# Norm transpositions moved to score banks, the last norms' affine step moved to GpSimd, one iteration's projections moved by three slots, and values issued before the fourth score

### What does this kernel compute?

```python
def ref(x):                                   # cut to what matters
    xn = layernorm(x)
    q, k, v = (xn @ Wq.T + bq, xn @ Wk.T + bk, xn @ Wv.T + bv)      # 16 heads of 8
    x = x + (softmax(q k^T / sqrt(8)) v) @ Wo.T + bo
    nodes = {-1: layernorm(x)}
    for c in range(6):                                              # 8 heads of 16
        q = ew[c,0] * (nodes[c-1] @ We[eq] + be[eq])
        k = ew[c,1] * (nodes[snode] @ We[ek] + be[ek])
        v = ew[c,2] * (nodes[vnode] @ We[ev] + be[ev])
        nodes[c] = act_w[c] * mha(q, k, v, Wq[c], Wk[c], Wv[c], Wo[c]) + q
    return x + layernorm(nodes[5], eps=1e-6) * ln_g + ln_b
```

### What was edited?

The token-order turns `t1` and `t2` no longer write all eight 128x128 transposes into one ring region at one slot; they are done in two halves of four, at two neighbouring slots, each into one score bank, which ScalarE copies out as 128x512. VectorE's statistics wait for a half at a time. The gain, the shift and the residual of the three output batches, three operations on 128x1024, go from VectorE (slots 27, 28 and 29) to GpSimd, behind its normalisation. In iteration 9 the projections of k, q1 and q stand three slots later. In slots without maxima the product with the values is issued ahead of the slot's fourth score instead of behind it.

```diff
@@ -153,13 +153,17 @@
 
     if g == G0 + 1:
         return [use for use, slot in AT_START if n == slot]
-    at = [("k", AT_K)] * has_proj(g) + [("q1", AT_Q1)] * has_q1(g) + [("q", AT_Q)] * has_proj(g) + [("v", AT_V)] * has_max(g)
+    late = 3 * (g == ATTN_STEPS + 1)
+    at = [("k", AT_K + late)] * has_proj(g) + [("q1", AT_Q1 + late)] * has_q1(g) + [("q", AT_Q + late)] * has_proj(g) + [("v", AT_V)] * has_max(g)
     apart = int(paired(g) and paired(g + 1))
     return [(kind, half) for kind, slot in at for half in range(2) if n == slot + half * apart]
 
 
 def preparations(g, n):
 
+    turns = [("t1", n - AT_T1)] * (tail(g) != "" and 0 <= n - AT_T1 < 2) + [("t2", n - AT_T2)] * (tail(g) == "mid" and 0 <= n - AT_T2 < 2)
+    if turns:
+        return turns
     if g == G0 + 1:
         in_x = [(kind, b, half) for b in range(1, B) for kind in ("x_t", "xhat_t") for half in range(2)]
         return [("wo", n - AT_START_WO)] * (0 <= n - AT_START_WO < 3) + in_x[n - AT_START_X:][:1] * (n >= AT_START_X)
@@ -181,10 +185,6 @@
     out = []
     if n == AT_OUT and has_out(g):
         out.append(("out", 0))
-    if n == AT_T1 and tail(g):
-        out.append(("t1", 0))
-    if n == AT_T2 and tail(g) == "mid":
-        out.append(("t2", 0))
     return out
 
 
@@ -754,7 +754,7 @@
                     aug_loads(g, 0)
                 if tail(g) == "mid":
                     b = (g - 1) // 2 if pair is None else pair + (g - 1) // 2
-                    evacuated(sp, g, pair, ("t1", 0))
+                    sc_emptied(sp, g, pair, ("t1", 1))
                     sp.dma_start(x1_tok[b], xtok[:, :, :]).then_inc(s["tok_stored"], 16)
                 if g == G0 + 1:
                     sc_emptied(sp, g, pair, ("wo", 2))
@@ -783,7 +783,7 @@
                 if g == STEPS - 1:
                     sp.dma_start(end_x, x1_tok[B - 1]).then_inc(s["end_in"], 16)
                 if tail(g) == "mid":
-                    evacuated(sp, g, pair, ("t2", 0))
+                    sc_emptied(sp, g, pair, ("t2", 1))
                     sp.dma_start(xt[b + 4], rest2).then_inc(s["xt_stored"], 16)
                     hold(sp, s["xt_stored"], value("mid", g, pair, 16, 16))
                     hold(sp, s["tok_stored"], value("mid", g, pair, 16, 16))
@@ -850,6 +850,14 @@
                     src = (x_in if kind == "x_t" else x_norm)[i]
                     for k in range(4):
                         last = pe.transpose(bank[:, 128 * k:128 * k + 128], src[:, 4 * use[2] + k, :], ident[:, :])
+                elif kind in ("t1", "t2"):
+                    if kind == "t1":
+                        evacuated(pe, g, pair, ("out", 0))
+                    else:
+                        pe.wait_ge(s["xhat_done"], value("tail", g, pair, 1))
+                    for k in range(4):
+                        src = node_t[:, 512 * i + 128 * k:512 * i + 128 * k + 128] if kind == "t1" else xhat[:, 4 * i + k, :]
+                        last = pe.transpose(bank[:, 128 * k:128 * k + 128], src, ident[:, :])
                 elif kind == "wo":
                     if i == 0:
                         pe.wait_ge(s["wo_in"], 48)
@@ -905,24 +913,12 @@
                 last.then_inc(s["scores_ready"], 1)
 
             def chore(g, pair, use):
-                kind, hg = use
-                if kind == "out":
-                    pe.wait_ge(s["loaded"], value("loads", g + 1, pair))
-                    pe.wait_ge(s["ctx_done"], value("out", g, pair, 1))
-                    region = claim(pe, g, pair, use)
-                    for half in range(2):
-                        last = pe.matmul(region[:, half, :], w_o[:, 0:D], ctx_t[:, (g - 1) % 2, 0, 512 * half:512 * half + 512], start=True, stop=True)
-                    last.then_inc(s["ring_full"], 1)
-                else:
-                    if kind == "t1":
-                        evacuated(pe, g, pair, ("out", 0))
-                    else:
-                        pe.wait_ge(s["xhat_done"], value("tail", g, pair, 1))
-                    region = claim(pe, g, pair, use)
-                    for k in range(NB):
-                        src = node_t[:, 128 * k:128 * k + 128] if kind == "t1" else xhat[:, k, :]
-                        last = pe.transpose(region[:, k // 4, 128 * (k % 4):128 * (k % 4) + 128], src, ident[:, :])
-                    last.then_inc(s["ring_full"], 1)
+                pe.wait_ge(s["loaded"], value("loads", g + 1, pair))
+                pe.wait_ge(s["ctx_done"], value("out", g, pair, 1))
+                region = claim(pe, g, pair, use)
+                for half in range(2):
+                    last = pe.matmul(region[:, half, :], w_o[:, 0:D], ctx_t[:, (g - 1) % 2, 0, 512 * half:512 * half + 512], start=True, stop=True)
+                last.then_inc(s["ring_full"], 1)
 
             def score(g, pair, n, j):
 
@@ -995,7 +991,7 @@
                     if n == AT_END_T[q]:
                         if q == 0:
                             evacuated(pe, STEPS - 1, None, ("out", 0))
-                            evacuated(pe, STEPS - 1, None, ("t1", 0))
+                            evacuated(pe, STEPS - 1, None, ("max", 2 * (SLOTS - LEAD) - 1))
                         end_turn(q)
                 if n == AT_END_B:
                     end_back(0)
@@ -1030,12 +1026,16 @@
                                 max_scores(g, pair, 2 * n + half, k)
                             continue
                         for k in range(2):
+                            if (half, k) == (1, 1) and not has_max_at(g, n):
+                                for t in pv_slots(g, n):
+                                    pv(g, pair, t)
                             if has_b(g):
                                 score(g, pair, n, 2 * half + k)
                             if has_max_at(g, n):
                                 max_scores(g, pair, 2 * n + half, k)
-                    for t in pv_slots(g, n):
-                        pv(g, pair, t)
+                    if has_max_at(g, n):
+                        for t in pv_slots(g, n):
+                            pv(g, pair, t)
 
             def aug_value(g, pair):
 
@@ -1109,6 +1109,9 @@
                 if kind in ("x_t", "xhat_t"):
                     dst = (x_turned if kind == "x_t" else xhat_turned)[i]
                     last = act.activation(dst[:, 512 * use[2]:512 * use[2] + 512], bank, ACT.Copy)
+                elif kind in ("t1", "t2"):
+                    dst = xtok[:, :, :].rearrange("p k d -> p (k d)") if kind == "t1" else rest_t[:, :]
+                    last = act.activation(dst[:, 512 * i:512 * i + 512], bank, ACT.Copy)
                 elif kind == "wo":
                     if i == 0:
                         last = act.activation(wo_t, bank[:, 0:D], ACT.Copy)
@@ -1124,14 +1127,6 @@
                     act.activation(q1[:, 2 * D:4 * D], bank[:, 0:2 * D], ACT.Copy)
                     last = act.activation(node_cols[:, 2:5:2], bank[:, 2 * D:2 * D + 2], ACT.Copy)
                 last.then_inc(s["exp_done"], 1)
-
-            def chore(g, pair, use):
-                if use[0] == "t1":
-                    region, free = filled(act, g, pair, use)
-                    act.activation(xtok[:, :, :].rearrange("p k d -> p (k d)"), flat(region), ACT.Copy).then_inc(free, 1)
-                elif use[0] == "t2":
-                    region, free = filled(act, g, pair, use)
-                    act.activation(rest_t[:, :], flat(region), ACT.Copy).then_inc(free, 1)
 
             def maximum_row(g, pair, use):
                 bank = sc_filled(act, g, pair, use)
@@ -1166,8 +1161,6 @@
                             projected(g, pair, use)
                         for use in preparations(g, n):
                             prepared(g, pair, use)
-                    for use in chores(g, n):
-                        chore(g, pair, use)
 
             def projected(g, pair, use):
                 kind, half = use
@@ -1306,6 +1299,22 @@
                 for k in range(NB):
                     last = pool.tensor_scalar(xhat[:, k, :], xtok[:, k, :], mv[:, k, 0:1], rstd[:, k:k + 1], ALU.subtract, ALU.mult)
                 last.then_inc(s["xhat_done"], 1)
+                if tail(g) == "last":
+                    finish(g, pair)
+
+            def finish(g, pair):
+
+                def row(t):
+                    return t[:, :].rearrange("p (o d) -> p o d", o=1).broadcast_to([128, NB, D])
+
+                pool.wait_ge(s["xhat_done"], value("tail", g, pair, 1))
+                pool.tensor_tensor(xhat[:, :, :], xhat[:, :, :], row(gain), ALU.mult).then_inc(s["final_step"], 1)
+                pool.wait_ge(s["final_step"], value("last", g, pair, 1, 3))
+                pool.tensor_tensor(xhat[:, :, :], xhat[:, :, :], row(shift), ALU.add).then_inc(s["final_step"], 1)
+                pool.wait_ge(s["final_step"], value("last", g, pair, 2, 3))
+                pool.wait_ge(s["x1_loaded"], value("last", g, pair, 16, 16))
```

(19 more changed lines are left out.)

### What did one profiled run look like?

One profiled execution on the slowest core, in us unless ns is written; L12 is line 12 of the kernel. 1 busy time (PEld: TensorE's weight loads), 2 busy tenths in 40 slices (PEclk: granted clock), 3 DMA queues, 4 the chain that ended last, 5 costly groups with the idle time before them and its releaser, 6 DMA issues.

```text
span 3088.2 us, 85255 instructions
## 1 busy us (share of the span) xinstructions
PE 2994.8 (97%) x36592; PEld 1191.4 (39%) x36592; DVE 2533.3 (82%) x2357; ACT 2392.9 (77%) x4655; POOL 833.5 (27%) x759
## 2 busy tenths in 40 slices
PE   6999999999999999999999999999999999999997
PEld 2222222222334444444444444444444444444432
DVE  6888888888778888888888888888888888887882
ACT  2688888888777778777777777787777877777777
POOL 6231324324123231223221222321232312232212
PEclk6799999999999999999999999999999999999999
DMA  3323322234433434433434333444334344334301
GB/s 103 98 63 82 81 73 75 57 103 107 101 92 91 96 93 107 98 95 82 107 91 117 92 97 86 100 97 110 89 86 102 95 107 93 96 86 103 75 25 37
DMA packets 165488, 277.05 MB, mean 90 GB/s; under 512 B 40699, under 2 KB 72315, under 8 KB 164966
## 3 DMA queue, kind: packets, MB, share of 16 engines
q1 hardware_dynamic: 164006, 270.42, 35.4%
q10 hardware_dynamic: 1104, 1.18, 0.1%
HBM read 185.93 MB, written 85.95 MB: 88 GB/s over the span
## 4 chain that ended last, share of the span: by engine, by line
PE 88%; ACT 5%; DVE 4%; issue 1%; DMA 1%; POOL 1%; SPq 0%; ACTq 0%; POOLq 0%; DVEq 0%
PE acc L965 28%; PE sc L933 27%; PE ring L945 23%; PE sc L904 5%; ACT probs L1162 4%; DVE mx L1503 3%; PE sc L900 2%; PE ring L914 2%; ACT ctx_t L1209 0%; POOL xhat L1307 0%; PE ring L924 0%; PE sc L852 0%; DMA res_sb<-resid 0%; PE sc L882 0%; DVE node_t L1445 0%
## 5 line engine op out<-in xcount | busy, mean ns | idle before, releaser
L1503 DVE TENSOR_REDUCE mx<-ring 128x1 f32<-128x1024 f32 x2048 | 2428.4, 1220 | 465.4 <-PE ring L945 455.5
L1162 ACT ACTIVATE probs<-sc 128x512 f32<-128x512 f32 x4096 | 2150.6, 603 | 520.5 <-PE sc L933 515.6
L945 PE MATMUL ring<-k_aug,q_aug 96*32 96x512 bf16 (+1 forms) x13312 | 1559.2, 382 | 28.7 <-DVE mx L1503 14.9
L933 PE MATMUL sc<-q_aug,k_aug 99*32 99x512 bf16 (+1 forms) x13312 | 1533.2, 380 | 33.7 <-ACT probs L1162 24.9
L965 PE MATMUL acc<-probs,v_sb 128*32 128x512 f32 x8192 | 1073.4, 595 | 4.0 <-ACT ctx_t L1209 3.9
L933 PEld LDWEIGHTS sc<-q_aug,k_aug 99*32 99x32 bf16 (+1 forms) x13312 | 420.3, 95 | 910.9 <-ACT probs L1162 527.3
L945 PEld LDWEIGHTS ring<-k_aug,q_aug 96*32 96x32 bf16 (+1 forms) x13312 | 416.9, 96 | 534.5 <-DVE mx L1503 258.7
L480 POOL CAST msp<-mx 128x32 bf16<-128x32 f32 x64 | 13.4, 210 | 1263.8 <-DVE mx L1503 1263.8
L965 PEld LDWEIGHTS acc<-probs,v_sb 128*32 128x32 f32 x8192 | 237.8, 109 | 227.6 <-issue 83.5
L480 POOL CAST ksp<-k 128x1024 bf16<-128x1024 f32 (+1 forms) x31 | 32.1, 1035 | 821.9 <-ACT k L1183 821.6
L1279 POOL TENSOR_TENSOR ctx_t<-ctx_t,rden_b 128x2048 f32<-128x2048 f32 x31 | 141.4, 4560 | 45.7 <-DMA rden_b<-rdens 45.7
(11 more groups left out here) (144 smaller groups left out, 927.5 us busy)
## 6 DMA issues: line engine op xcount, KB each, us to landing
k_aug<-parts_k SPq DMA_DIRECT2D x288, 128.0 KB
q_aug<-parts_q SPq DMA_DIRECT2D x288, 128.0 KB
parts_k<-ksp SPq DMA_DIRECT2D x24, 768.0 KB, 4.5
parts_q<-qsp SPq DMA_DIRECT2D x24, 768.0 KB, 3.6
res_sb<-resid SPq DMA_DIRECT2D x32, 512.0 KB, 6.8
xv<-xt SPq DMA_DIRECT2D x31, 512.0 KB, 5.4
rden_b<-rdens SPq DMA_DIRECT2D x248, 64.0 KB, 2.3
xk<-xt SPq DMA_DIRECT2D x30, 512.0 KB, 3.5
```

The costliest lines, as they stand in the source:

```text
L933: last = pe.matmul(bank[m, :], k_aug[rows, g % 2, h, 128 * kc + m.start:128 * kc + m.stop], q_aug[rows, g % 2, h, 512 * qh:512 * qh + 512] ...
L945: last = pe.matmul(region[m, half, :], q_aug[rows, par, h, 128 * qb + m.start:128 * qb + m.stop], k_aug[rows, par, h, 512 * half:512 * hal ...
L1162: act.activation(probs[:, n % PRING, score_head(g, n, j), :], bank, ACT.Exp).then_inc(s["exp_done"], 1)
L1503: dve.tensor_reduce(mx[:, at // 16, at % 16 // 2, h:h + 1], region, AX.XY, ALU.max).then_inc(free, 1)
```

### What were the times without the change?

| what | before |
| --- | --- |
| time, median of 3 runs | 3087.85 us (3085.39 to 3089.03) |
| the profiled execution: time; span | 3089.97 us; 3088.2 us |
| mean granted TensorE clock | 0.985 |
| busy, share of the span: TensorE, VectorE, ScalarE, GpSimd | 97%, 82%, 77%, 27% |
| the chain that ended last, by engine | TensorE 88%, ScalarE 5%, VectorE 4% |
| reduction of one maximum tile (VectorE, 2048 times) | 1220 ns |
| exponential of one score tile (ScalarE, 4096 times) | 603 ns |
| a GpSimd operation on 128x1024 f32 (the context's sum) | 2362 ns |

### What happened to the run time?

Run time stayed within half a per cent, down by 0.47%.

The changed kernel takes 3076.39 us, the median of 7 runs (3074.72 to 3076.64); the kernel before, beside it, 3088.11 us (7 runs). The ratio is 0.9953, with a 95% interval of 0.9944 to 0.9963: faster by 11 to 17 us. The profiled execution after has a span of 3073.9 us, 14.2 us less than before; it took 3076.39 us itself, the one before 3089.97 us, 1.9 us above its median.

A forecast was written before the change was run, and what follows sets the result against it. TensorE, busy 97% of the span, was taken to bound the kernel. Gains of 2.6, 5, 5 and 1.5 us less 1 us made 13 us (0.43%), so 3074.5 us was predicted, between 3068.5 and 3082.

The forecast's parts named there:

- the sum: Whole kernel: the four gains less what was taken off make 13 us, 0.43%.
- the turns: Seven first and four second turns: halves in score banks leave the ring alone, winning 5 us of copy and maxima waits.
- the 1 us taken off: Deduction of 1 us: iteration 9's maximum row may wait at slot 9, and added score banks may make short waits.
- eleven iterations: The change was said to touch eleven of the thirty-odd iterations.
- The reading that only waits can be won: Whole kernel: TensorE is busy 97% of the span, so the change can win only where TensorE now waits.
- The last norms: Iterations 29 and 30: three VectorE operations cost TensorE 2.6 us each; GpSimd takes them at about 2.4 us, winning 5 us.
- Iteration 9: Its projection waits 2.6 us for loads; three slots later they have landed, winning 2.6 us.
- The values: Last iteration: values before the fourth score split gaps at closing transpositions, open others after context copies and output product; net 1.5 us.
- The risks: Iteration 9's later split delays maximum row, context and output; GpSimd slows VectorE's maxima: loses about 15 us, 3090 us; slower 0.04.

### Why was the prediction right, and which of its terms were mis-sized?

The forecast was 3074.5 us, within 3068.5 to 3082; measured were 3076.39 us against 3088.11, faster by 0.47% with an interval of 0.37% to 0.56%. The main cause is that VectorE was freed of the three operations on gain, shift and residual in each of iterations 29 and 30, where its two reductions already fill 2.36 us of a slot of 2.61 us: with these operations put back alone, the two iterations were longer by 3.19 and 3.17 us, and the kernel took 3081.15 us (the kernel before, beside it, 3090.4). The second is the later place of iteration 9's projections, 4.3 us between the traces of before and after. The turns in halves gave 2.6 us outside the last iteration, and the last iteration itself is 2.4 us shorter.

That the sum came so near is partly luck. Its terms were 2.6, 5, 5 and 1.5 us less 1 us, 13 us together; three of them were too small by 0.8 to 1.7 us each, the turns were too large even with the 1 us taken off, and a loss of 1.7 us at the kernel's end was not in it. The forecast also counts eleven iterations that the change touches; they are eight (2, 4, 6, 8, 9 and 29 to 31), and no term rests on it.

**The reading that only waits can be won was right in the main.** TensorE is busy 97% in both kernels. In the 19 iterations that the change leaves alone the traces differ by 0.6 us out of 1784. The exception is iteration 9, where 1.7 us of the gain were not waiting but work at a lower clock.

**The last norms, forecast at 5 us, gave 6.4.** The mechanism was the one named: VectorE's work, not its place in the order. With the three operations on VectorE two slots later, when GpSimd had long ended the normalisation that they need, they still cost 0.96, 0.79 and 0.79 us in their slots; the wait for GpSimd was only 0.6 us of the 3.15 in each iteration. The forecast took the sum of the waits, 2.6 us an iteration, and the slots lost 3.1: TensorE's slots were 4.17, 3.40 and 3.40 us long instead of 2.61. The difference is in how a wait is counted, as TensorE's timeline before shows at the first of them:

```profile
2883.78 0.41 PE L945 MATMUL ring<-k_aug,q_aug 96*32 96x512 bf16 x4
2884.00 0.41 PE L933 MATMUL sc<-q_aug,k_aug 99*32 99x512 bf16 x4
2885.77 0.40 PE L945 MATMUL ring<-k_aug,q_aug 96*32 96x512 bf16 x4 [1.36 <-DVE mx L1503]
```

Undisturbed, the next group of matmuls starts 0.22 us after this one; the wait counts only from the end of its record, 0.41 us after its start. So some 0.19 us more than the wait is lost each time, three times in an iteration. The length of a slot against an ordinary one is the better measure.

GpSimd paid 2.38 us for each operation, as forecast, and TensorE lost nothing by it: VectorE's reductions beside them took 1218 ns, as elsewhere (1217). The Trainium skill, "SBUF — State Buffer", section "SBUF: two separate sides", says that VectorE and GpSimd exclude each other at a shared pair of ports only where VectorE's operation has two inputs in SBUF or a mode with two ports. The traces agree on both sides: reductions of one PSUM tile are not slowed, and in the last iteration of the kernel before the multiplication by the gain, with two SBUF inputs, took 3.38 us instead of 1.22 when it started beside an addition on GpSimd (the timeline of VectorE, then that of GpSimd):

```profile
3054.02 3.38 DVE L1434 TENSOR_TENSOR xhat<-xhat,gain 128x1024 f32<-128x1024 f32 x1 [8.78 <-POOL xhat L1307]
```

```profile
3053.95 2.37 POOL L1346 TENSOR_TENSOR q<-q,shift 128x1024 f32<-128x1024 f32 x1
```

The changed kernel pays this once: in the last iteration an operation of VectorE on 128x1, also with two SBUF inputs, took 1.17 us beside GpSimd's addition of the residual, where it took 0.15 before. It is off TensorE's path: with the three operations back on VectorE that iteration was as long up to its last product, within 0.03 us.

**Iteration 9, forecast at 2.6 us, gave 4.3.** This term was the wait of its first projection that the trace of the kernel before lists for the loads, and after the shift by three slots the loads did land in time. What was missed is that TensorE's clock falls behind that wait. In the kernel before, the windows ahead of and behind the first projection at 923.2 us show a clock of 1.00, then 0.64 on average:

```profile
920.00:923.20 3.20, 0.66 (x13) 0.11 (x4) 1.68 (x2) 1.57 (x3) 0.00 (x0) 1.00 1.10 138
923.20:927.50 4.30, 4.29 (x24) 1.36 (x28) 0.00 (x0) 2.06 (x4) 0.73 (x1) 0.64 1.09 140
```

By the microsecond, the clock was 1.00 until 924, 0.71 on average from 924 to 925, 0.50 from 925 to 927 and 1.00 again from 928 us: the lower of its two levels, 1.2 of 2.4 GHz, after 2.56 us in which TensorE had no work. Most of the projection and the scores behind it ran at half speed. Work lost so, 4.30 us at 0.64 and the next 2.50 us at 0.94, comes to 1.7 us, and with the wait it makes up the 4.3. With the shift alone undone, the wait was 2.21 us, the projection took 3.51 us instead of 1.98, and the two iterations 3.8 us more. With one slot of delay instead of three there was no wait, the clock stayed at 1.00 while the same loads ran (DMA share 1.10 from 920 to 924 us), the projection took its 1.98 us, and all of the gain was kept; so it was not the loads that slowed TensorE. The Trainium skill, "TensorE: Matmul & The Clock Gate", section "HAM oscillation — how this bites in real kernels", describes this: a wait for a DMA lets the clock fall, and the work behind the wait starts at half rate. The trace agrees in the fall but not in its moment: the projection began at 923.2 us at the full clock, and the fall came over a microsecond later. Single times can't show this part: with the shift undone 4 runs had a median of 3077.38 us, and they lie 5.4 us apart.

**The turns, forecast at 5 us, gave 2.6 outside the last iteration.** These are the transpositions to token order and back, now in halves through score banks. The forecast gave them the waits for the two copies, 2.2 and 1.3 us, and by that, of its 5 us, 1.5 us of the waits for the maxima, and took off 1 us for new waits in the score banks. The waits that it counted did go: those for the copies entirely, and those for the maxima fell by 7.0 us, of which 5.2 were the last norms', so 1.8 were the turns'. The term that was too small is the price of the score banks. TensorE's waits for these banks between 320 and 785 us, from iteration 2 into 7, are before

```profile
PE sc L933 <- ACT probs L1162: 11.1, 43, 0.3
```

and after

```profile
PE sc L929 <- ACT probs L1157: 16.8, 59, 0.6
```

In these iterations ScalarE, which empties the score banks, already held TensorE up, and the halves added 5.7 us of such waits where 1 us was taken off. With the turns whole in the ring again, these waits were 11.1 us as before; iterations 2, 4 and 6 were longer by 0.1, 0.4 and 0.7 us, and iteration 5 was 0.3 us shorter. Iterations 8, 29 and 30, where no new waits came, were longer by 0.75, 0.4 and 0.5 us. The sums of the waits do not add up to the 2.6 us; the lengths of the slots do.

**The values, forecast at 1.5 us net, gave 2.3.** With the product with the values behind the fourth score again, the last iteration was 2.3 us longer up to its last product. The signs were right: each slot with a closing transposition (those that finish the last batch) gains 0.51 us, and the two slots after ScalarE's copies of the context lose 0.43 us. What was left out is that each ordinary slot is 0.06 us shorter (2.18 instead of 2.24), and that no new gap opens after the output product.

**The risks did not come.** The maximum row of iteration 9 did not wait for the later split, and GpSimd did not slow VectorE's reductions. What the forecast had not named is the closing stretch, the work behind the last iteration's last product: it took 15.2 us instead of 13.5, because the clock stood at 0.53 in its last output product, 3.6 us long instead of 2.1. With the three operations back on VectorE it took 13.5 us, and with them on VectorE two slots later 15.1, so their place does not decide it, and it is not counted as part of the change; what sets it stays open. The four parts, 6.4, 4.3, 2.6 and 2.4 us, add up to 15.7 us without it and to 14.0 with it, and the span fell by 14.2. The parts interact a little: a whole turn in the last iteration costs 1.0 us beside the new place of the values, and 0.1 us beside the old one.

### What carries over to other kernels?

Where an engine off the critical path fills all but a quarter microsecond of each slot, an extra operation on it costs the slot most of its length (0.79 to 0.96 of 1.22 us here), in both places that were tried; an idle engine may do it at half the speed and still win. Price such an operation by the length of the slots that it disturbs, not by the sum of the waits, and look at the granted clock behind every wait of the matrix engine, for the clock's fall may cost a good part of the wait again, here two thirds. A part worth 4 us of 3080 is shown by laying two traces beside each other slot by slot, where over nine in ten undisturbed slots agree to 0.01 us, while repeated times agree to a few microseconds.

### What did the runs show of the hardware that was not expected?

TensorE's granted clock fell to 0.5 after waits of only 2.2 and 2.6 us in a stream that was otherwise full, in two kernels; after a stop of 1.94 us, in the run with the three operations two slots later, it stayed at 1.00. In the closing stretch, the same instructions with the same idle time before them ran once at 1.00 and once at 0.53, 2.1 against 3.6 us. The Trainium skill, "TensorE: Matmul & The Clock Gate", section "What's actually happening", says that the gate judges by a window that runs freely and does not start with the kernel; the two closings agree with that, but no run here moves one and the same kernel against it. And an operation of VectorE with two SBUF inputs took 3.38 us beside a GpSimd operation of 2.37 us (3.40 us in another kernel), and 1.22 us alone, as if it had waited until the other ended; one on 128x1 took 1.17 us instead of 0.15 and ended with the GpSimd operation beside it, within 0.01 us.
